# Self-attention q and k parts laid out in DRAM by (dimension, head), so that a stack load reads 8 KB runs

## The diff under test

A pure relayout of the q and k channels. In each of q and k, the 256 channels (columns of `w_attn`, biases, rotation tables) are put in the order (chunk c, dimension d, h') with head = 2h' + c, where they were (head, dimension). So a partition holds (d, h') and the two chunks are neighbouring heads. `parts_dram` has the chunk inside the partition, and for one d the 16 heads are one run of 16 x 256 x 2 B = 8 KB. A stack load reads 16 such runs, where it read 256 runs of 512 B. The store writes runs of 1 KB where it wrote 512 B. The number of DMAs and their bytes stay.

```diff
-        parts_dram = nc.dram_tensor("parts_dram", (2, 3, KC, P, T), bf16, kind="Internal").ap()
+        parts_dram = nc.dram_tensor("parts_dram", (2, 3, P, KC, T), bf16, kind="Internal").ap()
...
-                        sp.dma_start(parts_dram[n].rearrange("l c p t -> p (l c) t"),
-                                     parts[:, n].rearrange("p l c t -> p (l c) t")).then_inc(parts_stored[n], 16)
+                        sp.dma_start(parts_dram[n].rearrange("l p c t -> p l (c t)"),
+                                     parts[:, n].rearrange("p l c t -> p l (c t)")).then_inc(parts_stored[n], 16)
...
                             sp.dma_start(
-                                st[s * D1:(s + 1) * D1],
-                                parts_dram[n, order[s]].rearrange("c (h d) t -> d (c h) t", d=D1),
+                                st[s * D1:(s + 1) * D1].rearrange("d h t -> d (h t)"),
+                                parts_dram[n, order[s]].rearrange("(d h) c t -> d (h c t)", d=D1),
                             ).then_inc(stacks_loaded, 16)
...
-                    pair = w1[:, k, cs].rearrange("p (c two) -> p c two", two=2)
-                    sin = rope[:, 1].rearrange("p (c two) -> p c two", two=2)
-                    dst = rope_t[:, k, cs].rearrange("p (c two) -> p c two", two=2)
+                    pair = w1[:, k, cs].rearrange("p (c two h) -> p c two h", two=2, h=P // D1)
+                    sin = rope[:, 1].rearrange("p (c two h) -> p c two h", two=2, h=P // D1)
+                    dst = rope_t[:, k, cs].rearrange("p (c two h) -> p c two h", two=2, h=P // D1)
...
+def of_rows(v, axis):
+
+    shape = v.shape[:axis] + (P // D1, KC, D1) + v.shape[axis + 1:]
+    return np.moveaxis(v.reshape(shape), (axis + 1, axis + 2), (axis, axis + 1)).reshape(v.shape)
...
+    cos, sin = of_rows(cos, 0), of_rows(sin, 0)
```

More of the change, by code:

```diff
@@ L1092 @@
     arrays = {
-        "x": a["x"], "ctx": a["ctx_1024"], "w_attn": np.concatenate([w_attn[:, :2 * C], shared_rows(w_attn[:, 2 * C:], 1)], 1),
-        "bqk": b_attn[:2 * C].reshape(4, P).T,
-        "bqk_swapped": b_attn[:2 * C].reshape(C, 2)[:, ::-1].reshape(4, P).T,
+        "x": a["x"], "ctx": a["ctx_1024"], "w_attn": np.concatenate([of_rows(w_attn[:, :C], 1), of_rows(w_attn[:, C:2 * C], 1),
+                                  shared_rows(w_attn[:, 2 * C:], 1)], 1),
+        "bqk": of_rows(b_attn[:2 * C].reshape(2, C), 1).reshape(4, P).T,
+        "bqk_swapped": of_rows(b_attn[:2 * C].reshape(C, 2)[:, ::-1].reshape(2, C), 1).reshape(4, P).T,
         "bv1": shared_rows(b_attn[2 * C:], 0).reshape(-1, P).T, "w_proj": shared_rows(a["L0_attn_W_proj"], 0), "b_proj": a["L0_attn_b_proj"],
```

## The computation

```python
qkv = x @ W_attn + b_attn
q, k, v = jnp.split(qkv, 3, axis=2)
q = q.reshape(B, T, H, hd).transpose(0, 2, 1, 3)     # H = 16, hd = 16
k = k.reshape(B, T, H, hd).transpose(0, 2, 1, 3)
q = _rope_as_in_source(q)                            # pairs (2d, 2d+1), angle by head
k = _rope_as_in_source(k)
att = jnp.einsum('bhqd,bhkd->bhqk', q, k) * (1.0 / math.sqrt(hd))
att = softmax(where(causal, att, -inf))
```

## The kernel as it stood

| | before |
|---|---|
| median of 3 runs | 1130.55 us (1129.98 to 1131.98) |
| the profiled execution: its time | 1130.64 us |
| its span in the profile | 1128.8 us |
| mean granted TensorE clock (share of 2.4 GHz) | 0.983 |
| TensorE busy | 1056.8 us (94%) |
| VectorE busy | 825.3 us (73%) |
| ScalarE busy | 760.3 us (67%) |
| GpSimd busy | 227.9 us (20%) |
| data moved by DMA | 58.65 MB, mean 52 GB/s |
| DMA packets | 95482, of which 94192 under 2 KB |

### Its profile

How to read it: one execution, slowest core, us unless ns; L and a number is a source line. 1 busy time by engine, 2 the same in 40 slices (tenths; PEclk the granted TensorE clock), 3 DMA queues, 4 the chain that set the end, 5 groups by cost and what they waited for, 6 DMA issues and landing times.

```text
span 1128.8 us, 27198 instructions
## 1 busy us (share of the span) xinstructions
PE 1056.8 (94%) x8920; PEld 876.2 (78%) x8920; DVE 825.3 (73%) x3306; ACT 760.3 (67%) x2712; POOL 227.9 (20%) x294
## 2 busy tenths in 40 slices
PE   3479999999999999999999999999999999999983
PEld 2367788887878888887888888787888888787762
DVE  4545678778777878777777877877787787778483
ACT  3457767776766768676776777677677767667360
POOL 2030203131120313121130313113031311301111
PEclk9799999999999999999999999999999999999997
DMA  8761706225070703407060430607052250700000
GB/s 256 89 78 27 104 2 74 41 44 71 2 113 2 85 29 54 61 15 100 2 85 29 65 50 28 86 2 103 11 75 40 41 73 1 104 2 1 11 10 10
DMA packets 95482, 58.65 MB, mean 52 GB/s; under 512 B 5872, under 2 KB 94192, under 8 KB 95344
## 3 DMA queue, kind: packets, MB, share of 16 engines
q1 hardware_dynamic: 94912, 56.92, 33.5%
q10 hardware_dynamic: 432, 0.01, 0.0%
HBM read 40.13 MB, written 16.78 MB: 50 GB/s over the span
## 4 chain that ended last, share of the span: by engine, by line
PE 88%; DVE 6%; ACT 2%; DMA 1%; issue 1%; SPq 1%; POOL 0%; DVEq 0%; POOLq 0%; ACTq 0%
PE proj_bank L868 20%; PE probsT_bank L1002 15%; PE out_bank L1034 12%; PE proj_bank L876 10%; PE proj_bank L966 10%; PE score_bank L991 9%; PE proj_bank L922 4%; PE proj_bank L883 3%; PE score_bank L984 3%; DVE probsT L771 2%; DVE masked L733 1%; PE proj_bank L860 1%; DMA k_st<-parts_dram 1%; ACT probs L583 1%; SPq L400 0%
## 5 line engine op out<-in xcount | busy, mean ns | idle before, releaser
L583 ACT ACTIVATE probs<-masked,neg_max 128x128 f32<-128x128 f32 (+1 forms) x1024 | 457.3, 452 | 249.1 <-DVE neg_max L733 247.3
L771 DVE COPY probsT<-probsT_bank 128x384 f32<-128x384 f32 x512 | 259.7, 549 | 42.9 <-PE probsT_bank L1002 42.8
L733 DVE CUSTOM_DVE_ANT_0 masked<-score_bank,alibi 128x128 f32<-128x128 f32 (+1 forms) x512 | 154.9, 354 | 105.9 <-PE score_bank L991 97.4
L1002 PE MATMUL probsT_bank<-ident,probs 128*128 128x128 f32 x1536 | 218.7, 278 | 4.7 <-ACT probs L583 3.5
L733 DVE CUSTOM_DVE_ANT_0 masked<-score_bank,mask 128x128 f32<-128x128 f32 (+1 forms) x512 | 152.5, 355 | 73.2 <-PE score_bank L984 71.6
L1002 PEld LDWEIGHTS probsT_bank<-ident,probs 128*128 128x128 f32 x1536 | 174.0, 141 | 33.0 <-issue 16.2
L583 ACT ACTIVATION_READ_ACCUMULATOR probs<-masked,neg_max 128x1 f32 x1024 | 198.4, 194 | 0.0
L1034 PE MATMUL out_bank<-probsT,v 128*32 128x256 f32 (+3 forms) x2048 | 146.9, 334 | 9.0 <-DVE probsT L771 8.8
L1034 PEld LDWEIGHTS out_bank<-probsT,v 128*32 128x32 f32 (+1 forms) x2048 | 92.6, 124 | 66.8 <-DVE probsT L771 19.5
L436 POOL COPY recip<-recip_h 128x512 f32<-128x512 f32 x80 | 48.9, 611 | 403.3 <-DVE recip_h L752 394.9
L966 PE MATMUL proj_bank<-wo_s,y2T 128*128 128x256 f32 x512 | 120.2, 379 | 0.7 <-ACT recip L531 0.7
(11 more groups left out here) (111 smaller groups left out, 1944.8 us busy)
## 6 DMA issues: line engine op xcount, KB each, us to landing
parts_dram<-parts SPq DMA_DIRECT2D x32, 384.0 KB, 3.3
q_st<-parts_dram SPq DMA_DIRECT2D x96, 128.0 KB, 5.6
k_st<-parts_dram SPq DMA_DIRECT2D x96, 128.0 KB, 9.7
x_in<-in_x SPq DMA_DIRECT2D x16, 256.0 KB, 3.1
c_in<-in_ctx SPq DMA_DIRECT2D x16, 256.0 KB, 3.1
out<-y_out SPq DMA_DIRECT2D x16, 256.0 KB, 2.2
k<-in_wk SPq DMA_DIRECT2D x1, 1024.0 KB, 8.8
v<-in_wv SPq DMA_DIRECT2D x1, 1024.0 KB, 10.9
```

Of the source, the lines that this page charges most:

```text
L583: done = nc.scalar.activation(probs[:, t % HEAD_SLOTS, lo:hi], masked[:, t % 2, lo:hi], ACT.Exp, bias=neg_max[:, t % 2, q:q + 1], scale=-1 ...
L733: done = nc.vector.tensor_tensor_reduce(out=masked[:, t % 2, lo:hi], in0=score_bank[t % 2][:, lo:hi], in1=(mask1 if kind == 1 else alibi[: ...
L771: nc.vector.tensor_copy(probsT[:, copy_slot(t)], probsT_bank[t % 2][:, 0:SC]).then_inc(turned_copied, 1)
L1002: done = nc.tensor.transpose(probsT_bank[t % 2][:, c * P:(c + 1) * P], probs[:, t % HEAD_SLOTS, c * P:(c + 1) * P], ident[:])
```

## A guess before measuring

TensorE was taken to set the pace, waiting for stack loads only at the start. Loads landing sooner would save 9.0 us there: 1130.5 - 9.0 = 1121.5 us, 8 times in 10 between 1119 and 1126.

## Timing with the edit

The edit hardly moved the run time (-0.19%).

| | before | after |
|---|---|---|
| median | 1130.72 us (1128.39 to 1132.57, 17 runs) | 1128.82 us (1126.99 to 1130.48, 17 runs) |
| ratio | | 0.9981, 95% interval 0.9973 to 0.9988 |
| span of the profiled execution | 1128.8 us | 1126.1 us |
| DMA packets | 95482 | 37114 |
| share of the main DMA queue | 33.5% | 25.3% |

The medians lie 1.9 us apart, and the interval of the ratio corresponds to a gain of 1.4 to 3.1 us; 9 us had been forecast.

A forecast was written before the change was run, and what follows sets the result against it.

The forecast's parts named there:

- only the start can change: Whole run: TensorE waits for a stack load once, 12.4 us before the first score matmul; later batches' loads are hidden.
- the loads would run at 250 to 390 GB/s and be in 3 us after the last issue: Start, batch 0: 1.5 MB takes 4 to 6 us; last load, issued at about 33.8, lands near 36.8 us.
- What the change does remove: Start: the first score matmul moves from 45.6 to about 36.7 us, 9.0 us earlier, and what follows moves along.
- within 0.2%: Whole kernel: outcome band for a time within 0.2% of the kernel before, chance 0.04; faster 0.90, slower 0.06.
- setup is the next bound, near 36 to 37 us: Start: after the loads, TensorE waits for setup; VectorE finishes the biases at 35.9 us.
- the relayout costs nothing elsewhere: Setup and rotation: the permuted weights and the rotation keep their sizes and cost nothing more.
- The strongest way to the slower side: Every batch: 16 runs on few DMA engines, loads over 30 us, 10 us for each of 16, about 1290 us; slower 0.06.

## Looking back

### Why the prediction was wrong, point by point

**That only the start can change: right.** TensorE waits for a stack load once in the run, before batch 0, in the profile before and in the one after. Taking the first score matmul off the span leaves 1083.2 us before, 1081.6 after, and 1081.5, 1082.8 and 1082.9 in three runs with the rows of a load spread over distant partitions. Those five starts range from 37.6 to 45.6 us, a range of 8.0, and the rest of the run over 1.7. The rest doesn't follow the start; but 1.7 us is as much as the gain of the change, so single profiles can't divide that gain any finer. In the kernel before, the loads of later batches do run long (a k load lands after 9.7 us), but behind the heads of the batch before.

**That the loads would run at 250 to 390 GB/s and be in 3 us after the last issue: this step failed.** With the change, the last of the twelve stack loads of batch 0 was issued at 34.9 us and TensorE started at 44.5, so it landed after 9.6 us. The rate was taken from the weight loads of 14 to 23 us, which moved 390 GB/s, and put on the stack loads as if the length of their runs were what told them apart. It isn't. A weight load writes 128 partitions, a stack load 16 neighbouring ones. Writing into 16 neighbouring partitions is what held the loads: once they stood in a row, a packet of 8 KB took 1015 ns and a load 1.015 us, or 129 GB/s, and the twelve took 14.85 us from the first issue to the first score matmul, against 17.80 before the change. That is the main cause of the small gain, and it was shown by moving the rows alone. With the rows of a load six partitions apart and all else as in the changed kernel, the median packet of the run took 436 ns instead of 988, the loads 9.50 us, and the kernel 1122.44 us. With the same edit on the kernel before, whose runs are 512 B, the kernel took 1123.28 us.

How the place holds them is not shown. That the packets of sixteen DMA engines get in each other's way there is a reading, and one row limits it: the first load, on an empty queue, also wrote 16 neighbouring partitions, and its packets took 309 ns in the median. The packets of the second took 767 ns, of which at most 0.20 us ran beside those of the first. So the slow rate belongs to loads that follow each other closely, and the first of them doesn't show it.

By the Trainium skill, page SBUF — State Buffer, section Door 1: The DMA port swizzle, four neighbouring partitions lie on one port, and partitions 0 to 15 reach 4 ports of 16, measured there at 104 GB/s for a transfer of 1 MiB with an asymptote of about 109. The direction agrees with this case. The figure is near the 107 GB/s of the kernel before, where a load followed the last each 1.22 us, and lower than the 129 GB/s of the changed kernel; for these loads the measured figures stand. That it is groups of four partitions and no other grouping, no run here shows.

**What the change does remove: the term was there, and mis-sized.** Of the 9.0 us that were put on it (the first score matmul from 45.6 to 36.7 us, which is 8.9), the loads got 2.95 us shorter in the profiles, and the time fell by 1.9 us (1.4 to 3.1). Per load it is 17.80 - 14.85 over twelve, 0.25 us. The 1128.82 us lie 2.8 us above the upper end of the range, 1126. The ratio of 0.9981 is a gain of 0.19%, just inside the band "within 0.2%" that had a chance of 0.04, and its interval (0.12% to 0.27%) reaches over the edge of that band.

**That setup is the next bound, near 36 to 37 us: right in its time, but reached by no run.** The setup ended at 35.9 us before and at 37.7 after the change. With the rows spread by six it ended at 36.3 us, and the first score matmul started at 37.6, still released by the last k load. In the other two runs with spread rows the loads also came last, 1.8 and 2.2 us after the setup. The time with the rows six apart, 1122.44 us, is 7.8 us under the kernel before: near the size forecast for the change, and had by another edit.

**That the relayout costs nothing elsewhere: right.** VectorE was busy for 825.3 us before and after, and the instructions are 27198 in both.

**The strongest way to the slower side, that 16 runs would fall on few DMA engines: didn't happen.** Each load had 16 packets of 8 KB, and in the changed kernel all sixteen of the first load began within 0.20 us and took 309 ns or more each. So they were under way together, and not one after another on a few engines.

The hint was there before the change. The stretch from 33 to 46 us of that profile (the last three columns are granted clock, DMA share, GB/s):

```profile
33.00:46.00 13.00, 0.64 (x9) 0.43 (x6) 2.87 (x4) 0.58 (x1) 1.26 (x1) 0.70 1.25 124
```

The share is 1.25 at 124 GB/s, where from 14 to 23 us it is 1.04 at 390 GB/s. DMA engines at least as busy with a third of the bytes are held by something. Short runs explain that only if a short packet is slow by itself, and the same trace speaks against it: the packets of the two stores that write the q and k parts of batch 0 to DRAM are 512 B too and took 28 ns in the median, where those of the twelve loads that read them back took 89 ns. With the rows spread, the 512 B packets of the whole run took 27 ns in the median, against 67.

### What to carry to other kernels

Before lengthening the runs of a DMA, look at how many partitions it writes and how they lie: many loads of 128 KB into 16 neighbouring partitions each went at 129 GB/s with runs of 8 KB, and spreading the rows bought more than sixteen-fold longer runs did. Where rows are only summed over, as the contracted rows of a matmul, their order is free, and it can be chosen for the DMA; SyncE then took longer to issue a load (0.62 us instead of 0.46 with runs of 8 KB). And a rate read from one group of transfers may be put on another only if both sides of the transfer are alike; here a DMA share near 1 with a third of the GB/s was the sign that they weren't.

### What the runs showed of the hardware that was not expected

- Issuing a load whose partitions are spread took SyncE longer. With neighbouring rows in the changed kernel six k loads were issued in 2.74 us; with the rows six apart in 3.75 us, 0.62 us for one. With the rows spread, this issue is what the loads go by. In the kernel before the six took 3.19 us, and 3.87 us with the rows six apart.
- The same setup instructions took different times from one execution to the next. The setup's projection matmuls from about 20 us on ran in the changed kernel at 0.41 us each, one every 0.21 us, until 24.5 us. In the kernel before, and in the run of the changed kernel with the rows six apart, they ran at 0.28 us, one every 0.12 us, from 19.6 and 19.9 us on. The stores of the parts began at 26.20 us in the first case, and at 24.41 and 24.68 in the other two. Another run with the setup of the kernel before was slow until 24.5 us too, and began its stores at 25.82. The durations look like TensorE's two clock levels, 1.2 and 2.4 GHz, but the granted clock of the profile is 1.00 in all these stretches, so it isn't shown. One profile of each kernel would therefore have given 1.15 us for the change where the loads themselves got 2.95 us shorter.
